# An expert loop of a mixture-of-experts layer as straight code, with TensorE's weight offsets loaded every eighth block behind first-layer matmuls

### What is the reference?

```python
H = 256; I = 128; E = 32; K = 4; SH_I = 256
h = _rmsnorm(x, norm_w)
flat = h.reshape(-1, H)                                   # 1024 x 256, float32
logits = flat.astype(jnp.float32) @ router_w.T
scores = jax.nn.softmax(logits, axis=-1)
topk_w, topk_ids = lax.top_k(scores, K)
topk_w = topk_w / jnp.sum(topk_w, axis=-1, keepdims=True)
ids = topk_ids.reshape(-1)
sort_idx = jnp.argsort(ids)
xs = jnp.take(flat, sort_idx // K, axis=0)                # 4096 rows, sorted by expert
group_sizes = jnp.bincount(ids, length=E).astype(jnp.int32)
gu = lax.ragged_dot(xs, w1, group_sizes)                  # 256 -> 2 x 128
g, u = jnp.split(gu, 2, axis=-1)
ys = lax.ragged_dot(jax.nn.silu(g) * u, w2, group_sizes)  # 128 -> 256
y = jnp.zeros((T * K, H), ys.dtype).at[sort_idx].set(ys)
routed = jnp.sum(y.reshape(T, K, H) * topk_w[..., None].astype(ys.dtype), axis=1)
shared = jax.nn.silu(flat @ sg) * (flat @ su) @ sd
out = residual + (routed + shared).reshape(B, S, H)
```

### Which lines change?

The loop over blocks becomes straight code on all four engines that had it, with constants where there were registers (semaphore values, the place in the ring). On TensorE one load now takes 11 offsets (TURN + 3) instead of 8, in the blocks b with (b + 2) % 8 == 0 (6, 14, ..., 62) instead of every fourth, and stands behind the block's first-layer matmuls instead of ahead of them. The first load, ahead of block 0, stays. SyncE still loads its four row numbers every fourth block.

```diff
--- before.py
+++ after.py
@@ -55,6 +55,7 @@
 REGION = T + P
 ZERO_ROW = EXPERTS * REGION
 RING = 4
+TURN = 8
 TABLE_STEP = 2
 OFF_PAD = 5
 MAX_LEAD = 6
@@ -317,7 +318,7 @@
         below, below_rows = small("below", [P, EXPERTS], F32), small("below_rows", [P, EXPERTS], F32)
         rows_less = small("rows_less", [P, EXPERTS], F32)
         block_cols = small("block_cols", [P, 4], F32)
-        w_off = small("w_off", [1, OFF_PAD + MAX_BLOCKS + RING], I32)
+        w_off = small("w_off", [1, OFF_PAD + MAX_BLOCKS + TURN], I32)
         x_row = small("x_row", [1, 1 + MAX_BLOCKS + 2 * RING], I32)
         place = small("place", [P, 2 * TILES * TOPK], I32)
         place_f = small("place_f", [P, 2 * TILES * TOPK], F32)
@@ -425,18 +426,10 @@
             r = u % P_RING
             return probs[:, r, :] if r < P_RING // 2 else probs_high[:, r - P_RING // 2, :]
 
-        def over_blocks(engine, step):
-
-
-            head = 2 * RING - 1
-            turns = (MAX_BLOCKS - RING - head) // RING
-            for b in range(head):
-                step(b, b, b % RING, b // RING)
-            with engine.Fori(0, turns) as it:
-                for n in range(head, head + RING):
-                    step(it * RING + n, n, n % RING, it + n // RING)
-            for b in range(head + turns * RING, MAX_BLOCKS + 2):
-                step(b, b, b % RING, b // RING)
+        def over_blocks(step):
+
+            for b in range(MAX_BLOCKS + 2):
+                step(b, b % RING, b // RING)
 
         w1_v = w1_sb[:, :].rearrange("p (c e n) -> p c e n", e=EXPERTS, c=DC)
 
@@ -506,7 +499,7 @@
 
             def group(b):
 
-                sp.load(rows, x_row[0:1, bass.ds(b + RING + 1, RING)])
+                sp.load(rows, x_row[0:1, b + RING + 1:b + 2 * RING + 1])
 
             def load(r, n):
                 row = sp.snap(rows[n], min_val=0, max_val=ZERO_ROW)
@@ -522,15 +515,15 @@
             group(-1)
             load(RING - 1, 0)
 
-            def step(b, n, r, q):
+            def step(b, r, q):
                 g = (r + 1) % RING
                 if g == 0:
                     group(b)
-                if n + RING < MAX_BLOCKS:
+                if b + RING < MAX_BLOCKS:
                     sp.wait_ge(xs_turned, b + 1)
                     load(r, g)
 
-            over_blocks(sp, step)
+            over_blocks(step)
             for r in range(RING):
                 sp.wait_ge(ys_stored[r], 16 * len(range(r, MAX_BLOCKS, RING)))
             for t in range(TILES):
@@ -878,51 +871,51 @@
             pe.wait_ge(offsets_ready, 2)
             pe.wait_ge(shared_ready, 4)
 
-            def turn_x(b, n, r, q):
+            def turn_x(b, r, q):
                 pe.wait_ge(xs_loaded[r], 16 * q + 16)
                 for c in range(DC):
-                    last = pe.transpose(ps[:, 2 + n % 2, c * P:(c + 1) * P], xs_tok[:, r, c * P:(c + 1) * P], ident[:, :])
+                    last = pe.transpose(ps[:, 2 + b % 2, c * P:(c + 1) * P], xs_tok[:, r, c * P:(c + 1) * P], ident[:, :])
                 last.then_inc(xs_turned, 1)
 
 
 
-            offsets = [pe.alloc_register(f"offset{n}") for n in range(2 * RING)]
+            offsets = [pe.alloc_register(f"offset{n}") for n in range(TURN + 3)]
 
             def group(b):
 
-                pe.load(offsets, w_off[0:1, bass.ds(b - RING + OFF_PAD, 2 * RING)])
-
-            def offset(back):
-                return pe.snap(offsets[RING + back], min_val=0, max_val=(EXPERTS - 1) * D)
-
-            def step(b, n, r, q):
-                g = (r - (RING - 1)) % RING
-                if g == 0:
-                    group(b)
-                if n < MAX_BLOCKS:
-                    at = offset(g)
+                pe.load(offsets, w_off[0:1, b - 2 + OFF_PAD:b + 1 + TURN + OFF_PAD])
+
+            def offset(n):
+                return pe.snap(offsets[n], min_val=0, max_val=(EXPERTS - 1) * D)
+
+            def step(b, r, q):
+                since = (b + 2) % TURN
+                if b < MAX_BLOCKS:
+                    at = offset((since or TURN) + 2)
                     pe.wait_ge(xs_ready, b + 1)
                     for c in range(DC):
-                        last = pe.matmul(ps[:, n % 2, 0:D], xs_feat[:, r, c, :], w1_sb[:, bass.ds(at + c * EXPERTS * D, D)],
+                        last = pe.matmul(ps[:, b % 2, 0:D], xs_feat[:, r, c, :], w1_sb[:, bass.ds(at + c * EXPERTS * D, D)],
                                          start=(c == 0), stop=(c == DC - 1))
                     last.then_inc(gate_up, 1)
-                if 1 <= n <= MAX_BLOCKS:
+                if since == 0:
+                    group(b)
+                if 1 <= b <= MAX_BLOCKS:
                     pe.wait_ge(act_ready, b)
-                    pe.transpose(ps[:, 4 + (n - 1) % 2, 0:P], act_sb[:, (r - 1) % RING, :], ident[:, :]).then_inc(act_turned, 1)
-                if n + 2 < MAX_BLOCKS:
-                    turn_x(b + 2, n + 2, (r + 2) % RING, q + int(r >= RING - 2))
-                if n >= 2:
-                    at = offset(g - 2)
+                    pe.transpose(ps[:, 4 + (b - 1) % 2, 0:P], act_sb[:, (r - 1) % RING, :], ident[:, :]).then_inc(act_turned, 1)
+                if b + 2 < MAX_BLOCKS:
+                    turn_x(b + 2, (r + 2) % RING, q + int(r >= RING - 2))
+                if b >= 2:
+                    at = offset(since)
                     pe.wait_ge(act_feat_ready, b - 1)
-                    pe.matmul(ps[:, 6 + n % 2, 0:D], act_feat[:, (r - 2) % RING, :], w2_sb[:, bass.ds(at, D)],
+                    pe.matmul(ps[:, 6 + b % 2, 0:D], act_feat[:, (r - 2) % RING, :], w2_sb[:, bass.ds(at, D)],
                               start=True, stop=True).then_inc(down, 1)
-                if n == TABLE_STEP:
+                if b == TABLE_STEP:
                     fill_table()
 
-            turn_x(0, 0, 0, 0)
-            turn_x(1, 1, 1, 0)
-            group(-1)
-            over_blocks(pe, step)
+            turn_x(0, 0, 0)
+            turn_x(1, 1, 0)
+            group(-2)
+            over_blocks(step)
 
 
         @program.scalar
@@ -1028,21 +1021,21 @@
             act.wait_ge(blocks_ready, 2)
             act.activation(block_row[:, 1, :, :], block_onehot[:, :, :], ACT.Copy, scale=partition[:, 0:1]).then_inc(places_scaled[1], 1)
 
-            def step(b, n, r, q):
-                if n < MAX_BLOCKS:
+            def step(b, r, q):
+                if b < MAX_BLOCKS:
                     act.wait_ge(gate_up, b + 1)
-                    act.activation(silu_sb[:, r, :], ps[:, n % 2, 0:P], ACT.Silu).then_inc(silu_ready, 1)
-                if n + 2 < MAX_BLOCKS:
-                    turn_x_copy(b + 2, n + 2, (r + 2) % RING)
-
-            def turn_x_copy(b, n, r):
+                    act.activation(silu_sb[:, r, :], ps[:, b % 2, 0:P], ACT.Silu).then_inc(silu_ready, 1)
+                if b + 2 < MAX_BLOCKS:
+                    turn_x_copy(b + 2, (r + 2) % RING)
+
+            def turn_x_copy(b, r):
                 act.wait_ge(xs_turned, b + 1)
-                act.activation(xs_feat[:, r, :, :].rearrange("p c q -> p (c q)"), ps[:, 2 + n % 2, 0:D],
+                act.activation(xs_feat[:, r, :, :].rearrange("p c q -> p (c q)"), ps[:, 2 + b % 2, 0:D],
                                ACT.Copy).then_inc(xs_ready, 1)
 
-            turn_x_copy(0, 0, 0)
-            turn_x_copy(1, 1, 1)
-            over_blocks(act, step)
+            turn_x_copy(0, 0)
+            turn_x_copy(1, 1)
+            over_blocks(step)
 
 
         @program.vector
@@ -1269,11 +1262,11 @@
                                       ALU.is_equal).then_inc(positions_ready, 1)
                 add_shared(t)
 
-            def step(b, n, r, q):
-                if 1 <= n <= MAX_BLOCKS:
+            def step(b, r, q):
+                if 1 <= b <= MAX_BLOCKS:
                     dve.wait_ge(act_turned, b)
-                    dve.tensor_copy(act_feat[:, (r - 1) % RING, :], ps[:, 4 + (n - 1) % 2, 0:P]).then_inc(act_feat_ready, 1)
-                if n == TABLE_STEP + 1:
+                    dve.tensor_copy(act_feat[:, (r - 1) % RING, :], ps[:, 4 + (b - 1) % 2, 0:P]).then_inc(act_feat_ready, 1)
+                if b == TABLE_STEP + 1:
 
                     dve.wait_ge(rows_found, 1)
                     table = ps[:, 5, 0:MAX_BLOCKS]
@@ -1281,17 +1274,17 @@
                                                   op0=ALU.is_lt, op1=ALU.mult))
                     dve.scalar_tensor_tensor(out=row_i[:, :], in0=table, scalar=-float(P), in1=unused[:, :],
                                              op0=ALU.add, op1=ALU.add).then_inc(rows_ready, 1)
-                if n < MAX_BLOCKS:
+                if b < MAX_BLOCKS:
                     dve.wait_ge(silu_ready, b + 1)
-                    dve.tensor_tensor(act_sb[:, r, :], silu_sb[:, r, :], ps[:, n % 2, P:2 * P], ALU.mult).then_inc(act_ready, 1)
-                if n >= 2:
```

(10 more changed lines are left out.)

### What does the profiler show before the change?

One profiled execution on the slowest core, in us unless ns is written; L12 is line 12 of the kernel. 1 busy time (PEld: TensorE's weight loads), 2 busy tenths in 40 slices (PEclk: granted clock), 3 DMA queues, 4 the chain that ended last, 5 costly groups with the idle time before them and its releaser, 6 DMA issues.

```text
span 413.7 us, 8563 instructions
## 1 busy us (share of the span) xinstructions
PE 328.6 (79%) x3007; PEld 221.1 (53%) x3008; DVE 242.1 (59%) x637; ACT 159.6 (39%) x305; POOL 158.8 (38%) x258
## 2 busy tenths in 40 slices
PE   0767486789899888989989897959999999999400
PEld 0315353345465544645657644448888888888300
DVE  3212168477787988778732217793555555555467
ACT  1324033243455444654677734132433333333100
POOL 5242134132445433422435443031655555555500
PEclk9999699695999999999999996998999999999955
DMA  5199989961347102106103290212544545543295
GB/s 187 27 121 116 118 113 128 369 227 59 129 142 224 47 27 82 50 5 216 40 2 101 70 342 28 77 38 65 166 152 152 152 155 155 159 152 128 77 332 174
DMA packets 45326, 52.76 MB, mean 128 GB/s; under 512 B 4720, under 2 KB 41744, under 8 KB 45296
## 3 DMA queue, kind: packets, MB, share of 16 engines
q1 hardware_dynamic: 37952, 35.95, 35.4%
q0 software_dynamic: 4944, 13.51, 10.6%
q10 hardware_dynamic: 2400, 2.89, 2.0%
HBM read 28.08 MB, written 17.83 MB: 111 GB/s over the span
## 4 chain that ended last, share of the span: by engine, by line
PE 60%; DVE 19%; DMA 8%; issue 5%; ACT 4%; POOL 3%; SPq 1%; ACTq 0%; POOLq 0%; DVEq 0%
PE ps L906 14%; PE ps L747 7%; PE ps L917 7%; PE ps L703 6%; DVE row_max L1082 5%; PE ps L728 5%; DVE x_sb L1307 4%; PE ps L676 4%; PE ps L884 3%; PE ps L800 3%; DMA k_stack<-parts 3%; PE ps L767 2%; PE ps L911 2%; DMA router_sb<-in_L_ffn_router_w 2%; DVE pos_onehot L1266 2%
## 5 line engine op out<-in xcount | busy, mean ns | idle before, releaser
L1082 DVE TENSOR_REDUCE row_max<-ps 128x1 f32<-128x512 f32 (+3 forms) x152 | 93.1, 655 | 27.2 <-PE ps L706 24.0
L645 POOL DMA_INDIRECT pair_dram<-ys_sb,row_i x63 | 60.5, 961 | 54.0 <-DVE ys_sb L1292 41.3
L703 PE MATMUL ps<-k_stack,q_stack 96*128 96x512 bf16 (+3 forms) x192 | 57.6, 353 | 18.9 <-DVE row_max L1082 10.6
L906 PE MATMUL ps<-w_sb,xs_feat 128*128 x252 | 67.0, 389 | 1.3 <-ACT xs_feat L1040 0.5
L728 PE MATMUL ps<-q_stack,k_stack 98*128 98x128 bf16 x576 | 50.5, 226 | 6.3 <-DMA q_stack<-neg_max 4.3
L906 PEld LDWEIGHTS ps<-w_sb,xs_feat 128*128 128x128 f32 x252 | 47.0, 192 | 12.5 <-issue 6.7
L728 PEld LDWEIGHTS ps<-q_stack,k_stack 98*128 98x128 bf16 x576 | 37.7, 102 | 18.6 <-issue 12.4
L1034 ACT ACTIVATE silu_sb<-ps 128x128 f32<-128x128 f32 x63 | 17.5, 278 | 64.6 <-PE ps L906 64.6
L1275 DVE COPY act_feat<-ps 128x128 f32<-128x128 f32 x63 | 18.4, 292 | 38.9 <-PE ps L911 38.8
L621 POOL DMA_INDIRECT xs_dram<-h_tok,slot_i x32 | 32.2, 1007 | 15.7 <-DVE slot_i L1170 10.4
L917 PE MATMUL ps<-w_sb,act_feat 128*128 x126 | 38.2, 386 | 0.0
(11 more groups left out here) (159 smaller groups left out, 463.8 us busy)
## 6 DMA issues: line engine op xcount, KB each, us to landing
w_sb<-in_L_ffn_w SPq DMA_DIRECT2D x8, 1024.0 KB, 6.4
xs_tok<-xs_dram SPq DMA_DIRECT2D x63, 128.0 KB, 2.3
xs_dram<-zeros SPq DMA_DIRECT2D x1, 4096.0 KB, 15.5
gathered<-pair_dram SPq DMA_DIRECT2D x8, 512.0 KB, 7.3
q_stack<-parts SPq DMA_DIRECT2D x20, 128.0 KB, 7.0
k_stack<-parts SPq DMA_DIRECT2D x20, 128.0 KB, 6.7
w_sb<-in_L_ffn_w SPq DMA_DIRECT2D x1, 2048.0 KB, 8.5
w_sb<-in_L_ffn_w ACTq DMA_DIRECT2D x1, 2048.0 KB, 10.5
```

What stands on the lines that cost most here:

```text
L645: pool.indirect_dma_start(pair_dram, bass.IndirectOffsetOnAxis(row_i[:, b:b + 1], 0), ys_sb[:, b % RING, :], None).then_inc(ys_stored[b % ...
L703: last = pe.matmul(ps[:, a % 2, n * kw:(n + 1) * kw], query(slice(0, ROWS), i, h), k_stack[0:ROWS, h, k0:k0 + kw], start=True, stop=not di ...
L906: last = pe.matmul(ps[:, n % 2, 0:D], xs_feat[:, r, c, :], w1_sb[:, bass.ds(at + c * EXPERTS * D, D)], start=(c == 0), stop=(c == DC - 1))
L1082: dve.tensor_reduce(row_max[:, part, i, heads[0]:heads[-1] + 1], ps[:, a % 2, 0:len(heads) * kw].rearrange("p (h k) -> p h k", h=len(heads ...
```

### What were the times without the change?

| what | value |
|---|---|
| time, median of 3 runs | 411.83 us (409.25 to 414.81) |
| profiled execution: its own time | 416.52 us |
| profiled execution: span | 413.7 us |
| TensorE matmul busy | 328.6 us (79%) |
| VectorE, ScalarE, GpSimd busy | 242.1, 159.6, 158.8 us |
| first layer of block 0 starts | 274.44 us |
| first layer of block 3, after the table of rows | 284.68 us |
| TensorE's last matmuls start | 386.33 us |
| gather of the first tokens in the chain | 391.81 us |

### What did the forecast say?

TensorE was taken to set the pace in the expert loop. Of 4.3 us lost there, 0.5 us was left for the loads: 4.3 - 0.5 = 3.8 us, 411.83 - 3.8 = 408.0 us, range 404.8 to 411.0.

### Did it help?

Slower: a run takes 3.0% more time than it did.

| | before | after |
|---|---|---|
| time, median of 4 runs each | 413.32 us (409.25 to 417.25) | 424.59 us (420.8 to 426.63) |
| profiled execution: time, span | 416.52, 413.7 us | 424.98, 423.2 us |
| first turn of an input block starts | 273.38 | 276.26 |
| first layer of block 3 starts | 284.68 | 285.52 |
| first layer of block 62 starts | 384.43 | 392.28 |

The ratio is 1.0296, with a 95% interval of 1.0171 to 1.0421: the kernel became slower, and whether by more than 2% the interval leaves open. In the kernel after, the first layer is L897, the turn of the gated rows L904, the turn of the input L877, the second layer L910.

The account below looks back on a forecast made before the run.

Parts of the forecast that it names:

- the late tops: TensorE's expert loop: blocks after a jump back start late, 0.37 us at one top; all losses 4.3 us, mostly the jump's.
- the 0.5 us for the loads: TensorE's register loads, 16 cut to 8 behind 0.86 us or more of first-layer matmuls: mostly hidden, 0.5 us left for all.
- the rival: Loop tops on TensorE: the load, not the jump, costs; half the loads leave about half, near 409.7 us; no chance given.
- this rival: Straight code on five engines, fetched beside block traffic: 0.32 us lost in every block, 427.7 us; slower by over 2%: 0.04.

### Why was the prediction wrong?

The prediction took the time of the late tops (4.3 us) as won, allowed 0.5 us for the loads that stay, and came to 408.0 us, range 404.8 to 411.0. Measured were 424.59 us. The term that failed is the 0.5 us for the loads: they cost 12.4 us. The late tops were worth 4.0.

**The main cause is where the loads of the weight offsets start.** The change made them start 4 bytes past a multiple of 16 bytes in SBUF, where the loads before started at one. A load of 8 words took 644 ns before; the new one of 11 words took 3219 ns, about 290 ns for each word. With one constant changed, so that the same 11 words start at a multiple of 32 bytes, the load took 1679 ns, TensorE lost no more than 0.07 us in any of the blocks with a load, and the stretch from the first layer of block 3 to that of block 62 took 95.9 us in place of 106.8 (kernel time 405.61 us in one run, of which some 7 us of the difference belong to an attention part that ended sooner). The other way round, the kernel before with nothing changed but that constant, to 4 bytes past, had loads of 2223 ns for its 8 words; the stretch took 122.8 us in place of 99.75, and the kernel 440.94 us beside 417.64. Both directions agree.

Point by point:

1. *The first block of a loop turn starts some 0.3 us late (a late top), and the jump back, not the load, carries that loss.* Right, as far as the runs part them. With straight code and the old 17 loads, block 3 to block 62 took 95.75 us against 99.75 with the loop. In the trace of the kernel before, TensorE's own weight loads stand behind 0.4 to 0.5 us of "issue" at these tops, and behind no other engine. What of the 4.0 us belongs to the jump and what to the register arithmetic of the loop was not parted. The Trainium skill ("Runtime: NRT & Kernel Launch", Instruction fetch mechanics) says that a taken branch outside the fetched pages stalls until the target's page is there, while straight code is streamed. The late tops and their absence fit that; no run here shows which pages were held.
2. *The load hides behind 0.86 us of first-layer matmuls, 0.5 us for all.* This step failed, and it is the one that carries the miss. It named no length for the load, neither the old 0.64 us nor the new one, and left out which words the new one takes and where they start. The hiding itself is real: loads of up to 1.81 us, longer than the 0.86 us counted on, cost next to nothing. Loads of 3 us are too long for it. In the kernel after, the blocks behind the seven loads of blocks 6 to 54 took 1.34 to 2.04 us more than 1.63, 11.0 us in all, and the eighth load, behind the last first layer, shows 1.39 us of idle time, which goes into the tail: 12.4 us in place of 0.5.
3. *If the load is the cost, half as many loads cost about half as much.* This was the rival, and it was wrong in kind: the number fell from 17 to 9 with the first one, and the time in loads rose from 17 x 0.644 = 10.9 us to 9 x 3.2 = 29 us. Its 409.7 us took every load to cost what it did before, and missed as well.
4. *Straight code might be slow to fetch.* It isn't here: in the three straight kernels with short loads every block from block 4 to block 60 takes 1.62 or 1.63 us, but for 1.70 us in two blocks of the one with loads of 1.68 us. The 427.7 us of this rival lies near the measured time by accident: the loss came in every eighth block, and from the loads.
5. *What TensorE gains or loses arrives in full.* Right. From block 3 to block 62 the kernel after took 106.76 us against 99.75, 7.0 us more: 11.0 for the loads, less the 4.0 of the late tops. From there to the first gather it took 9.13 against 7.38, 1.75 more, of which 1.39 is the last load. That is 8.8 us of the 9.5 between the two spans. The rest, 0.7 us, comes from outside the loads and the tops: the attention part, which is the same code, ended 2.9 us later in this profile, at a mean clock of 0.83 against 0.89 over its first 100 us; the blocks 0 to 2 gave 2.0 us back, where the profile before has a granted clock of 0.51 from 279 to 281 us and this one 1.00; and what follows the first gather took 0.1 us less. Such differences come and go between executions: over the eight profiles of this case, with the same code in the attention part, the first turn of an input block starts between 268.97 and 278.94 us. The interval of the ratio, 1.7% to 4.2%, holds the 8.8 us (2.1%) as well as the difference of the medians (2.7%).

The first load of all, ahead of block 0, was long too, and TensorE waited 1.81 us for it instead of 0.46 us for ScalarE. It cost nothing: TensorE then waited 0.73 instead of 2.08 us for VectorE, which is busy with a one-hot table at that time (one instruction of 5.54 us, from 275.16).

So the idea of the change, to write the loop out and load half as often behind the first layer, lost by the start of its loads alone. With 12 offsets in a load and a start at a multiple of 32 bytes, block 3 to block 62 took 95.74 us, 4.0 less than before; its time of 407.16 us, a ratio of 0.9886 to the kernel before with an interval of 0.9753 to 1.0018, fits the forecast of 408.0 but doesn't show a gain by itself.

A load hides if it is short enough. Behind the four first-layer matmuls the aligned ones of 11 words, 1.50 to 1.81 us long, cost at most 0.07 us in a block; those of 2.97 to 3.79 us lost 1.34 to 2.04 us each, their length less 1.6 to 1.8 us.

### What carries over to other kernels?

When a load of registers from SBUF is moved or made longer, work out the byte at which each one starts, in every turn, and read how long it takes in the sequencer's rows: it isn't counted as busy, and shows only as "issue" ahead of a later instruction. Here, with starts at multiples of 16 bytes and a length in multiples of four words, four words took about 300 ns (400 in the median of the loads of 12), where from other starts every single word took about 290 ns; moving the table by one word was the whole remedy. A gain from a loop written out and a loss from another part of the same change can both be there (4.0 us won, 12.4 us lost here), so blocks are compared one by one ahead of the sum.

### What was not expected of the hardware?

- A register load of SBUF words seems to cost by accesses, which is read from these durations: from a multiple of 16 bytes 4 words took 0.30 us, 8 words 0.59 to 0.64, 12 words 0.87 at best (1.21 in the median), 11 words 1.50 at best (1.68 in the median; two groups and three singles would be 1.5); off a multiple of 16 bytes 8 words took 2.22 to 2.37 us, 11 words 3.22, 12 words 3.46. A longer load can be the shorter one in time: 12 words in 1.21 us against 11 in 1.68, from the same start.
- A start 8 bytes past a multiple of 16 (2372 ns) is no better than one 4 bytes past (2223 ns).
- The Trainium skill ("Runtime: NRT & Kernel Launch", Instruction fetch mechanics) gives about 200 ns per register for a TENSOR_LOAD, which that page describes as a load of sequencer registers from HBM; the loads here have the same name in the trace and read SBUF. Their figures lie on both sides of it: 74 to 81 ns per register for 4 and 8 words from a multiple of 16 bytes, 101 and 153 for 12 and 11 words from there, and 278 to 297 ns from other starts.
